# Moving the shared expert of layer 1 out of the attention stage into the stage of the routed experts

**Profile.** The page is one execution under the profiler, slowest core; times in us unless marked ns, Lnnn a source line. Parts: engine busy times, 40 slices in busy tenths (PEclk is TensorE's granted clock), DMA queues, the critical chain, the costliest instruction groups (busy, mean ns, idle before and its releaser), DMA issues. The chain is left out here.

```text
span 1145.3 us, 19227 instructions
## 1 busy us (share of the span) xinstructions
PE 928.0 (81%) x5657; PEld 788.5 (69%) x5657; DVE 645.6 (56%) x2295; ACT 463.4 (40%) x1745; POOL 534.0 (47%) x588
## 2 busy tenths in 40 slices
PE   4997869999998698886379999999999982998700
PEld 3663447888887588875378888888888881886600
DVE  3604036766775466654368888888888871343300
ACT  1414542323322255543246666666666550322100
POOL 1300023555557345656327654454545443467781
PEclk8969978878888899999589999999999985999955
DMA  9523875667777867774878813511414000899767
GB/s 306 183 67 98 240 222 133 192 202 204 220 209 173 262 212 217 229 216 162 244 132 205 211 63 122 175 66 37 161 47 126 11 15 19 230 288 236 126 69 151
DMA packets 156664, 185.55 MB, mean 162 GB/s; under 512 B 15907, under 2 KB 136889, under 8 KB 156562
## 3 DMA queue, kind: packets, MB, share of 16 engines
q1 hardware_dynamic: 108722, 117.67, 35.6%
q0 software_dynamic: 30656, 46.46, 18.3%
q10 hardware_dynamic: 17184, 20.19, 5.1%
HBM read 96.19 MB, written 103.63 MB: 174 GB/s over the span
## 5 line engine op out<-in xcount | busy, mean ns | idle before, releaser
L1679 ACT ACTIVATE att<-bank,mx 128x77 f32<-128x77 f32 x512 | 159.8, 349 | 120.3 <-DVE mx L1743 120.3
L1642 POOL DMA_INDIRECT slots_d<-rows,place x128 | 128.2, 1001 | 76.3 <-DVE place L1831 45.5
L1679 ACT ACTIVATION_READ_ACCUMULATOR att<-bank,mx 128x1 f32 x512 | 118.0, 230 | 0.0
L960 POOL DMA_INDIRECT y_d<-rows,targets x78 | 81.5, 1045 | 67.2 <-DVE rows L1291 43.3
L1903 PE MATMUL bank<-vwo_hi,attT_hi 128*128 128x256 f32 x320 | 93.6, 292 | 0.0
L1904 PE MATMUL bank<-vwo_lo,attT_hi 128*128 128x256 f32 x320 | 90.6, 283 | 0.0
L1905 PE MATMUL bank<-vwo_hi,attT_lo 128*128 128x256 f32 x320 | 90.6, 283 | 0.0
L1758 DVE TENSOR_TENSOR attT_lo<-bank,attT_hi 128x512 fp32r<-128x512 f32 (+2 forms) x128 | 58.5, 480 | 50.8 <-ACT attT_hi L1669 20.7
L1903 PE MATMUL bank<-wqk_hi,xa_hi 128*128 128x462 f32 (+1 forms) x192 | 72.1, 376 | 7.1 <-DVE xa_lo L1748 5.0
L1313 PE MATMUL bank<-wd_hi,act_hi 128*128 128x256 f32 (+1 forms) x206 | 71.8, 349 | 2.5 <-POOL act_lo L921 1.4
L927 POOL DMA_INDIRECT slots_d<-rows,place x64 | 63.8, 996 | 15.9 <-issue 15.7
(11 more groups left out here) (302 smaller groups left out, 2734.9 us busy)
## 6 DMA issues: line engine op xcount, KB each, us to landing
expert_gate_up<-in_wgu SPq DMA_DIRECT2D x40, 256.0 KB
rows<-slots_d SPq DMA_DIRECT2D x39, 260.0 KB
slots_d<-zrow SPq DMA_DIRECT2D x8, 1168.0 KB
expert_rows<-slots_d SPq DMA_DIRECT2D x32, 292.0 KB
x_res<-y_d POOLq DMA_DIRECT2D x14, 512.0 KB, 12.2
expert_down<-in_wd SPq DMA_DIRECT2D x40, 128.0 KB
wqk_d<-wqk SPq DMA_DIRECT2D x32, 154.0 KB, 3.5
vwo_d<-vwo SPq DMA_DIRECT2D x16, 308.0 KB
```

The costliest lines, as they stand in the source:

```text
L960: pool.indirect_dma_start(y0_d, bass.IndirectOffsetOnAxis(ap=tgt0[:, s % NY0, b:b + 1], axis=0), y_rows(s, b), None, bounds_check=T * K0 - ...
L1642: pool.indirect_dma_start(slots_d, bass.IndirectOffsetOnAxis(ap=place[:, 1 - par, k:k + 1], axis=0), rows[:, 1 - par, :], None, bounds_che ...
L1679: last = act.activation(att[:, par, h * S:(h + 1) * S], bank[:, a, i * S:(i + 1) * S], ACT.Exp, scale=-1.0, bias=mx[:, par, h:h + 1], accu ...
```

**Starting point.**

| | before |
|---|---|
| median of 3 runs | 1142.46 us (1140.24 to 1143.99) |
| profiled execution, its own time | 1146.99 us |
| its span | 1145.3 us |
| PE (TensorE) busy over the span | 928.0 us (81%) |
| DVE (VectorE) busy | 645.6 us (56%) |
| ACT (ScalarE) busy | 463.4 us (40%) |
| POOL (GpSimd) busy | 534.0 us (47%) |
| 700 to 800 us (stage three): PE, DVE, ACT, POOL busy | 95.16, 85.29, 62.27, 48.79 us, granted clock 1.00 |
| 950 to 1000 us (end of three, start of four): the same | 28.43, 12.15, 8.61, 17.89 us, granted clock 0.71 |
| 1000 to 1050 us (stage four): the same | 46.64, 19.04, 13.11, 34.79 us, granted clock 1.00 |
| 1100 to 1146 us (its end): the same | 0.00, 0.00, 0.00, 17.23 us |

**Task.**

```python
x = x + tanh(g_xattn[1]) * L1_xattn(layernorm(x), ctx_1024, mask, W_Q, W_K, W_V, W_O)
h = layernorm(x)
logits = h @ gate_w.T                      # 32 experts, the 4 largest are taken
topk_w = softmax(logits) of those 4, divided by their sum
routed = sum over the 4 of topk_w * (silu(g_e) * u_e) @ w_down[e],  g_e, u_e = split(h @ w_gate_up[e])
shared = (silu(g_s) * u_s) @ shared_w_down,                         g_s, u_s = split(h @ shared_w_gate_up)
x = x + tanh(g_ffn[1]) * (routed + shared)
```

**Change tried.** The shared expert no longer runs tile by tile in stage three. The transposed, normalised rows of all tiles stay in SBUF (xbT), and the shared expert runs on chunks of 512 tokens: three chunks behind the last step of stage three, and five in stage four, one every fifth step from step 4. Its result no longer joins x in stage three; it overwrites x in SBUF once the tiles are stored. Its tanh with two multiplications becomes one Silu and one multiplication. In stage three ScalarE, VectorE and TensorE get a new order in a step, and the rows and places have three buffers instead of two. In stage four the odd experts add onto the output, the even ones onto the second sum; that sum is loaded to SBUF in four parts, VectorE adds it to the shared expert's result, and eight adding DMAs put the chunks onto the output.

```diff
+        xbT = sb("xbT", [P, KD, T], at=late)
+        sgu = sb("shared_gate_up", [P, KD, 2 * P], at=late)
+        sdn = sb("shared_down", [P, D], at=late)
+        shS = sb("shared_silu", [P, CHUNK], at=late)
+        actS = sb("shared_hidden", [P, CHUNK], at=late)
+        sh_mm, sh_silu, sh_hid, sh_down = sem("shared_mm"), sem("shared_silu_ready"), sem("shared_hid"), sem("shared_down_mm")
+        sh_out, SH = lg_out, CHUNKS
+        EARLY_SHARED = 3
...
+        def shared_banks(c):
+            return 2 * c if c < EARLY_SHARED else 6
+
+        def shared_up_job(pe, c):
+            at = shared_banks(c)
+            if c > EARLY_SHARED:
+                pe.wait_ge(sh_out, SH + c)
+            for half in range(2):
+                for k in range(KD):
+                    last = pe.matmul(bank[:, at + half, :], sgu[:, k, half * P:(half + 1) * P],
+                                     xbT[:, k, c * CHUNK:(c + 1) * CHUNK], start=k == 0, stop=k == KD - 1)
+            last.then_inc(sh_mm, 1)
+
+        def shared_silu_job(act, c):
+            act.wait_ge(sh_mm, c + 1)
+            want(act, sh_hid, c)
+            act.activation(shS[:], bank[:, shared_banks(c), :], ACT.Silu).then_inc(sh_silu, 1)
+
+        def shared_hidden_job(dve, c):
+            dve.wait_ge(sh_silu, c + 1)
+            want(dve, sh_down, c)
+            dve.tensor_tensor(actS[:], shS[:], bank[:, shared_banks(c) + 1, :], ALU.mult).then_inc(sh_hid, 1)
+
+        def shared_down_job(pe, c):
+            at = shared_banks(c)
+            pe.wait_ge(sh_hid, c + 1)
+            for t in range(CT):
+                last = pe.matmul(bank[:, at + t // 2, (t % 2) * D:(t % 2 + 1) * D], actS[:, t * P:(t + 1) * P], sdn[:],
+                                 start=True, stop=True)
+            last.then_inc(sh_down, 1)
+
+        def shared_out_job(dve, c):
+
+            at = shared_banks(c)
+            dve.wait_ge(sh_down, c + 1)
+            dve.tensor_scalar(x[:, c * CT:(c + 1) * CT, :], bank[:, at:at + 2, :].rearrange("p a (t n) -> p (a t) n", n=D),
+                              tg[:, 3:4], None, ALU.mult).then_inc(sh_out, 1)
...
+            y0 = xbT[:, KD - 1, T - CT * K0 * D:].rearrange("p (n k d) -> p n k d", n=CT, k=K0)
...
-            rows = sb("rows", [P, 2, ROW], at=three)
-            xbT = sb("xbT", [P, 2, KD, P], at=three)
+            rows = sb("rows", [P, 3, ROW], at=three)
...
+            place = sb("place", [P, 3, K1], I32, at=three)
...
-                        sp.wait_ge(sd_added, n + 1)
+                        sp.wait_ge(av_added, n + 1)
...
                     def step(n, par, scores, values, routes, dispatch):
+                        if values:
+                            evict_att(n - 1, 0)
                         if scores:
                             exps(n, par, 0)
+                        if values:
+                            evict_att(n - 1, 1)
                         if routes:
                             act.wait_ge(b_T, n - 1)
-                            want(act, r_mm, n - 3)
-                            act.activation(xbT[:, par, :, :].rearrange("p k t -> p (k t)"), bank[:, 6, 0:D], ACT.Copy)\
-                               .then_inc(b_xT, 1)
-                        if values:
-                            evict_att(n - 1, 0)
-                            evict_att(n - 1, 1)
-                        if scores:
-                            exps(n, par, 1)
+                            act.activation(xbT[:, :, (n - 2) * P:(n - 1) * P], bank[:, 6, 0:D].rearrange("p (k t) -> p k t", k=KD),
+                                           ACT.Copy).then_inc(b_xT, 1)
                         if values:
                             evict_att(n - 1, 2)
                         if scores and n + 1 < TILES:
                             evict_a(n + 1, 1 - par)
+                        if scores:
+                            exps(n, par, 1)
                         if routes:
-                            act.wait_ge(r_out, n - 1)
-                            want(act, actS_ready, n - 3)
-                            act.activation(thg[:, par, :], bank[:, 7, 0:P], ACT.Tanh, scale=0.5).then_inc(thg_ready, 1)
                             act.wait_ge(ngm_ready, n - 1)
                             act.activation(ew[:, par, :], lg1[:, par, :], ACT.Exp, bias=ngm[:, par, :]).then_inc(ew_ready, 1)
                         if scores:
                             exps(n, par, 2)
 
                     steps_pipelined(first, step)
+                    for c in range(EARLY_SHARED):
+                        shared_silu_job(act, c)
...
                             chain.need(picked)
-                            want(dve, sent[mp], 16 * K1 * (m // 2))
-                            dve.tensor_copy(place[:, mp, :], slot8[:, mp, 0:K1]).then_inc(place_ready, 1)
+                            want(dve, sent[m % 3], 16 * K1 * (m // 3))
+                            dve.tensor_copy(place[:, m % 3, :], slot8[:, mp, 0:K1]).then_inc(place_ready, 1)
+                        if values:
+                            low_att(n - 1, 0)
                         if scores:
                             largest(n, par, 1)
-                            largest(n, par, 2)
-                        if dispatch:
-                            dve.wait_ge(sd_mm, m + 1)
-                            dve.scalar_tensor_tensor(tile(m), bank[:, 5, D:2 * D], tg[:, 3:4], tile(m), ALU.mult, ALU.add)\
-                               .then_inc(sd_added, 1)
                         if later:
                             experts_added(n + 2)
                             dve.wait_ge(a_xn, n + 1)
                             sums("a", n + 2, par)
-                        if values:
-                            low_att(n - 1, 0)
+                        if scores:
+                            largest(n, par, 2)
                         if later:
                             stats("a", n + 2, par)
                         if values:
                             low_att(n - 1, 1)
+                            low_att(n - 1, 2)
+                        if ahead:
+                            low_a(n + 1, 1 - par)
                         if routes:
                             dve.wait_ge(r_mm, r + 1)
                             dve.tensor_copy(lg1[:, par, :], bank[:, 7, 256:256 + E1]).then_inc(r_out, 1)
-                        if values:
-                            low_att(n - 1, 2)
-                        if routes:
                             dve.wait_ge(r_out, r + 1)
                             top4 = chain.mark(dve.max(t8[:, par, :], lg1[:, par, :]))
-                        if ahead:
-                            low_a(n + 1, 1 - par)
-                        if routes:
                             chain.need(top4)
                             dve.tensor_scalar(ngm[:, par, :], t8[:, par, 0:1], -1.0, None, ALU.mult).then_inc(ngm_ready, 1)
...
-                            dve.wait_ge(thg_ready, r + 1)
-                            want(dve, sd_mm, r - 1)
-                            half = chain.mark(dve.scalar_tensor_tensor(hid[:, par, :], thg[:, par, :], 1.0, bank[:, 7, 0:P],
-                                                                       ALU.add, ALU.mult))
                             chain.need(took)
                             took = chain.mark(dve.tensor_scalar(mselb[:, par, :], tk[:, par, :], NEG, None, ALU.is_equal))
-                            chain.need(half)
-                            dve.scalar_tensor_tensor(actS[:, par, :], hid[:, par, :], 0.5, bank[:, 7, P:2 * P],
-                                                     ALU.mult, ALU.mult).then_inc(actS_ready, 1)
...
+                    for c in range(EARLY_SHARED):
+                        shared_hidden_job(dve, c)
+                    dve.wait_ge(out_stored, 16 * TILES)
+                    for c in range(EARLY_SHARED):
+                        shared_out_job(dve, c)
...
+                    def score(n, par, a):
+                        if a == 0:
+                            pe.wait_ge(wqk_in, 32 * (n // 8 + 1))
+                            pe.wait_ge(a_xT, n + 1)
+                        want(pe, exp_done, 3 * n + a - 2)
...
                         if dispatch:
                             pe.wait_ge(msel_ready, m + 1)
-                            pe.wait_ge(actS_ready, m + 1)
                             to = bank[:, 7, 288:288 + E1]
                             pe.matmul(to, tri[:], mselb[:, mp, :], start=True, stop=False)
                             pe.matmul(to, allone[:], cum[:, mp, :], start=False, stop=False)
                             pe.matmul(to, onerow[0:1, :], ebase[0:1, :], start=False, stop=True).then_inc(pos_mm, 1)
-                        if scores:
-                            score(n, par)
-                        if dispatch:
-                            pe.wait_ge(av_added, min(m + 2, TILES))
```

(122 more changed lines are left out.)

**Outcome.** New time over old: 0.9737, so faster.

The changed kernel takes 1110.72 us (median of 4 runs, 1105.79 to 1121.59) against 1141.35 us (1139.51 to 1143.99): a ratio of 0.9737, with a 95% interval of 0.97 to 0.9774. The profiled execution took 1107.31 us, 3 us under the median, and its span is 1105.2 us. The kernel before ran again beside the experiments, 1143.45 us beside the first four and 1143.04 us beside the last two in the median; one of its executions there took 3017.95 us and is left out of the ratios.

What follows compares the result with a forecast made beforehand. The prediction took TensorE to limit stage three, VectorE close behind, and VectorE's chain to hold the changed step near 9.8 us. Terms: -52 + 6 + 8 + 6 = -32 us, giving 1110 us, range 1093 to 1130 us.

Steps and rivals of the forecast that it cites:

- -52 us in the attention stage: Stage three: a step falls from 11.5 us to near 9.8 us, 1.6 us for each of 32 steps.
- +6 us between the stages: Between stages three and four: three chunks run with TensorE cold and row loads waiting, much hidden; 6 us on the path.
- +8 us in the stage of the routed experts: Stage four: five chunks lengthen TensorE's steps, which pace GpSimd only in the first third; 8 us.
- +6 us at the end: End: 4 MB also loaded ahead of the merge, starting only some 4 us earlier and sharing DMA engines; 6 us more.
- the loop that then holds its steps: Stage three: VectorE's own chain, now waiting for the router's exponential, should hold a step near 9.8 us.
- TensorE alone could run a step in 9.4 us: Stage three: without shared-down, gate and up products and the waiting ahead, TensorE's step falls from 11.5 to about 9.4 us.
- The forecast's way to a slow kernel: Stage three: router-row eviction keeps steps at 11.3 us, boundary and tail cost 20 us or more; near 1156 us; slower 0.05.
- an eviction wait of 1.16 us should mostly go: Stage three: VectorE's 1.16 us wait for ScalarE's eviction mostly goes, as it now stands ahead of the second exponentials.
- TensorE paces: Stage four: TensorE's steps, lengthened by five chunks, pace GpSimd only in the first third; counted as 8 us.

**Why the prediction was right, and where a step of it missed.**

The forecast was 1110 us, as -52 us in the attention stage, +6 us between the stages, +8 us in the stage of the routed experts and +6 us at the end. The kernel took 1110.72 us. The direction, the stage that gains and the loop that then holds its steps were right. That the sum came out within 1 us is luck: by the traces the four stretches changed by -40.1, -3.4, -0.5 and +11.1 us, each 5 to 12 us from its term, and the misses cancel. The traces' spans differ by 40.1 us, 6.2 of them ahead of anything that was changed.

**The main cause.** The gain comes from the attention stage, 40.1 us from the first to the last score, because two limits were shortened together. Before, TensorE had about 10.9 us of work in a step of 11.47 us, and a ring, a closed loop of waits between VectorE and ScalarE that no step can undercut, was as long as the step. The move of the shared expert shortens TensorE's work, the new order of the three engines shortens the ring. The experiments show that neither part does it: with the shared expert moved but the old order the kernel took 1153.36 us, slower than the 1143.45 us of the kernel before that ran beside it; with the new order alone it took 1133.03 us; with both 1110.72 us. The undisturbed steps say the same: 11.47 us before, 11.27 us with the move alone, 11.08 us with the order alone, 10.06 us with both. The move alone even loses: in its trace the longer end costs 11 us and the steps give only 8 us back; 5.5 us more, a load that landed late ahead of the first score, may be chance. In steps the two parts save 0.20 and 0.39 us alone and 1.41 us together.

**The step length.** It was forecast that TensorE alone could run a step in 9.4 us and that VectorE's chain, waiting for the router's exponential, would hold it near 9.8 us. TensorE's work is 9.44 us (10.06 us less its one wait of 0.62 us). The step is held by the loop that was named: VectorE is busy 92.71 of 100 us and waits for that exponential 0.38 us a step, and from one such wait to the next the rows run through VectorE's scaling and largest scores and ScalarE's exponentials and evictions in 10.06 us. The size was off, 10.06 us and not 9.8 us. The working doesn't fully add up either: 11.5 us less 0.6, 1.0 and 0.35 us is 9.55 us and not 9.4 us, 32 steps of 1.6 us are 51 us and not 52 us, and the two rows from which 11.5 us were read stand 11.58 us apart, where a regular step is 11.47 us. Summed from the first to the last score the gain is 40.1 us and not 52 us: 1.41 us for a regular step instead of 1.6 us, and six steps near the start together gain 2.7 us less than regular ones would; one of them took 12.81 us, at a mean granted clock of 0.87 and at 0.50 from 608 to 610 us. The forecast's way to a slow kernel was that TensorE would wait for ScalarE's eviction of the router's rows. That wait is the 0.62 us; it doesn't keep the step at 11.3 us.

**Which part of the change earns it.** The forecast began from the work taken off TensorE and added that an eviction wait of 1.16 us should mostly go. It gave no price to either alone, and so didn't say that the first is worth 0.2 us a step without the second. When, with the shared expert moved, the second exponentials alone were put behind the last eviction, the step went from 11.27 to 11.06 us and the kernel took 1142.9 us. The remaining 1.0 us came only with the whole new order; its waits point to the first eviction, which leaves the ring once TensorE transposes between the scores, but that was not tried by itself. The third row buffer is worth little: without it the changed kernel took 1114.16 us, within the noise, and 4.7 us more from first to last score in its trace.

**Between the stages.** 6 us were forecast as a cost. The stage of the routed experts does start 3.8 us later behind the last scatter of the attention stage, as the last results of the three chunks end it. But from the last score to that scatter the pipeline drains in 27.7 us instead of 34.9 us (32.6 us with the move alone, 32.4 us with the order alone), so the stretch became 3.4 us shorter; the forecast had no term for the drain. With all of the moved work left out the kernel took 1110.23 us: its net price is nothing that can be measured. Some of the 3.8 us come back at once, as the first scatter stands 12.9 us behind the start of that stage and 15.0 us without the chunks: 1.45 us because the first row load lands sooner, and 0.6 us by the clock, as the first gate and up products take 2.50 us and not 3.13 us. The Trainium skill, "TensorE: Matmul & The Clock Gate", section "What's actually happening", says that the throttled clock is the default and that activity releases it; by that rule work at the boundary warms TensorE for the next stage. The trace agrees only in part: the granted clock is 1.00 from 920 to 924 us with the chunks and 0.50 without them, but TensorE then waited 4.68 us for the rows, the clock was back at 0.54 from 924 to 926 us, and the first transposes take 1.97 us in both.

**In the stage of the routed experts.** 8 us were forecast, as TensorE's longer steps were thought to pace GpSimd at first. The stretch from the first to the last scatter went from 129.14 to 128.68 us, with TensorE busy 50.00 of 50 us. With the chunks left out it was 129.4 us. The step that failed is that TensorE paces: behind the first scatter GpSimd waited 4.6 us for results before and 4.4 us after, and goes by its own 1.85 us for each scatter and by their landing. That the eight result buffers carry it over the steps in which a chunk runs fits this; no run changed their number.

**At the end.** 6 us were forecast and 11.1 us came (30.94 to 42.06 us). The direction was right, that a load of 4 MB ahead of the adding DMAs costs more than its earlier start saves; the size of the term was not. Without the load the kernel took 1107.21 us and the trace's end is 8.2 us shorter, which the times alone can't confirm; the remaining 3 us lie in the adding DMAs, which took 29.6 us for 4 MB from SBUF and 26.6 us from DRAM. The Trainium skill, "DMA: Bandwidth & Descriptors", section "Issuing engines are not separate DMA queues", says that DMAs started by different engines run on the same 16 DMA engines and interleave. The trace agrees as far as it tells: the load was issued by SyncE and the adds by GpSimd, and from the first add to the end are 32.7 us beside the load and 29.6 us without it, though the last adds also wait for the load's last part, 15.34 us on its way.

**What to carry to other kernels.**

When an engine is busy 95% of a step, look for the ring of waits through the other engines before pricing work that is taken off it: if the ring is as long as the step, only shortening both pays, and a part tried alone can look like a loss. An eviction that others wait for belongs ahead of a long group of independent operations on its engine, and the producer must be ordered so that it can stand there: moving the group alone gave 0.2 of 1.2 us a step here. Work moved to a place where its engine isn't the limit can cost nothing that is measurable, but what it does to the data's way out (here a sum that must be loaded and added at the end) is priced apart.

**What the runs showed of the hardware that was not expected.**

- TensorE's clock can fall in a stage that is busy throughout, where the engine is only idle for short times. With the move and the old order TensorE was idle some 1.4 us in each 11.27 us step, in pieces of 0.3 to 0.6 us, and about every third step held a stretch at 1.2 GHz, half of the full 2.4 GHz: that step took 12.80 us at a mean granted clock of 0.87, and 34.1 us for three steps is only 0.3 us more than without it. In the changed kernel, idle for 0.62 us of 10.06 us, no such dip stands between 612 and 896 us. The idle time alone doesn't tell when: with the second exponentials put later TensorE was idle 10.6% of the time from 640 to 840 us, as much as with the whole old order (10.7%), and only one dip stands there, at 658 to 664 us, instead of four. What brings the dips stays open.
- Unchanged code ahead of the change took between 540.6 and 549.5 us over the profiles of this study, a spread of 9 us. Spans of single profiles can't decide a question of 3 us. Steps cut within a profile repeat better, 10.05 to 10.07 us in four kernels with the new order and the move, though a stretch that holds a load needn't: the one up to the first score took 17.9 us once and 12.2 to 12.5 us otherwise.
